# The two layer norms of an attention and MLP part taken per batch, in a kernel of 8 cores

## What was changed

`b_stats`, `b_pow`, `b_xn`, `rows_high` and `rows_low` take one batch (2 of the 4 tiles) per step instead of both, so each of them stands twice in the list, with the batch as its piece. The second norm's statistics of a batch wait for that batch's rows alone, and `gram` of a batch waits for that batch's split rows alone; `b_turn` still waits for both batches. The arithmetic is the same. The whole list of steps has a new order, with new PSUM banks, and the passes on zeros stand at other steps (the numbers in `KEEP_BUSY` sum to 74 pairs before and to 77 after).

```diff
 ORDER = [
...
-    ("high", 1, 3, 0), ("low", 1, 3, 0), ("f1", 1, 1, 0, 5), ("f1", 1, 1, 1, 0), ("head_out", 0, 0, 0),
-    ("head_out", 0, 0, 1), ("gelu", 1, 1, 0), ("f1", 1, 1, 2, 6), ("f1", 1, 1, 3, 4), ("b_stats", 0, 0, 0),
-    ("b_pow", 0, 0, 0), ("gelu", 1, 1, 1), ("f2", 1, 1, 0, 1), ("f2", 1, 1, 1), ("b_xn", 0, 0, 0),
-    ("b_turn", 0, 0, 0, 3), ("gelu", 1, 1, 2), ("gelu", 1, 1, 3), ("f2", 1, 1, 2), ("rows_high", 0, 0, 0),
-    ("rows_low", 0, 0, 0), ("b_high", 0, 0, 0), ("f2", 1, 1, 3), ("gram", 0, 0, 0, 7), ("gram_high", 0, 0, 0),
-    ("f2_out", 1, 1, 0), ("stats", 1, 4, 0), ("b_turn", 0, 0, 1, 2), ("gram", 0, 1, 0, 5), ("pow", 1, 4, 0),
-    ("gram_low", 0, 0, 0), ("t1", 0, 0, 0, 0, 6), ("t1", 0, 0, 1, 4, 1), ("t1_odd", 0, 0, 0), ("gram_high", 0, 1, 0),
...
+    ("head", 0, 0, 0, 7), ("head", 0, 0, 1, 1), ("high", 1, 3, 0), ("low", 1, 3, 0), ("f1", 1, 1, 0, 3),
+    ("f1", 1, 1, 1, 0), ("f1", 1, 1, 2, 5), ("f1", 1, 1, 3, 4), ("gelu", 1, 1, 0), ("f2", 1, 1, 0, 6),
+    ("head_out", 0, 0, 0), ("head_out", 0, 0, 1), ("b_stats", 0, 0, 0), ("b_stats", 0, 0, 1), ("gelu", 1, 1, 1),
+    ("b_pow", 0, 0, 0), ("gelu", 1, 1, 2), ("gelu", 1, 1, 3), ("b_pow", 0, 0, 1), ("b_xn", 0, 0, 0),
+    ("b_xn", 0, 0, 1), ("rows_high", 0, 0, 0), ("f2", 1, 1, 1), ("rows_high", 0, 0, 1), ("f2", 1, 1, 2),
+    ("f2", 1, 1, 3), ("rows_low", 0, 0, 0), ("rows_low", 0, 0, 1), ("gram", 0, 0, 0, 2), ("gram", 0, 1, 0, 7),
+    ("f2_out", 1, 1, 0), ("stats", 1, 4, 0), ("pow", 1, 4, 0), ("gram_high", 0, 0, 0), ("gram_low", 0, 0, 0),
+    ("b_turn", 0, 0, 0, 1), ("b_turn", 0, 0, 1, 3), ("t1", 0, 0, 0, 0, 5), ("t1", 0, 0, 1, 4, 6),
+    ("gram_high", 0, 1, 0), ("gram_low", 0, 1, 0), ("t1_even", 0, 0, 0), ("t1_even", 0, 0, 1), ("xn", 1, 4, 0),
...
 ]
-KEEP_BUSY = {("spread", 0, 0, 0): 6, ("look", 0, 0, 0): 1, ("kv_bias", 0, 0, 0): 3, ("kv", 0, 0, 0): 4,
-             ("kv", 0, 0, 1): 2, ("qk", 1, 0, 1): 4, ("unit", 0, 0, 0): 4, ("wo", 0, 0, 0): 2, ("sum", 1, 0, 0): 2,
-             ("unit", 1, 0, 0): 5, ("f2", 1, 0, 0): 1, ("turn_v", 0, 1, 0): 4, ("state", 1, 1, 0): 3,
-             ("sum", 1, 1, 0): 6, ("f1", 0, 1, 0): 4, ("turn", 0, 4, 0): 13, ("head", 0, 0, 0): 4,
-             ("f1", 1, 1, 1): 6}
+KEEP_BUSY = {("spread", 0, 0, 0): 5, ("spread", 1, 0, 0): 1, ("turn", 0, 0, 0): 3, ("kv", 0, 0, 0): 4,
+             ("conv", 1, 0, 0): 2, ("state", 1, 0, 0): 3, ("qk", 1, 0, 1): 1, ("sum", 1, 0, 0): 4,
+             ("turn", 0, 1, 0): 5, ("head_bias", 0, 0, 0): 4, ("q", 0, 1, 0): 1, ("gate", 0, 1, 0): 1,
+             ("kv", 1, 1, 0): 1, ("q", 1, 1, 0): 1, ("qk", 1, 1, 0): 5, ("qk", 1, 1, 1): 1, ("sum", 1, 1, 0): 5,
+             ("f1", 0, 1, 0): 7, ("turn", 0, 4, 0): 13, ("head", 0, 0, 0): 4, ("f1", 1, 1, 2): 6}
@@ -1329,6 +1331,10 @@
 
         return s == LAST[0] and b >= LAST[1] - 1
 
+    def of_batch(n):
+
+        return slice(n, J, NB)
+
     def wait_all(eng, reads):
 
         for signal, k in reads:
@@ -1352,8 +1358,10 @@
     def gpsimd(pool, step, s, b, n):
         if step == "b_pow":
 
-            pool.wait_ge(ln_step[s], 3 * b + 3)
-            pool.tensor_tensor(rstd[s][:], var[s][:], minus_half[:, 0:J], ALU.pow).then_inc(ln_rstd[s], 1)
+            tiles = of_batch(n)
+            pool.wait_ge(ln_step[s], 3 * (NB * b + n) + 3)
+            pool.tensor_tensor(rstd[s][:, tiles], var[s][:, tiles], minus_half[:, 0:C], ALU.pow)\
+                .then_inc(ln_rstd[s], 1)
 
         elif step == "w_low":
 
@@ -1364,9 +1372,12 @@
 
         elif step == "rows_high":
 
-            pool.wait_ge(xn_made[s], 1)
-            pool.sem_inc(passed)
-            pool.tensor_scalar(xns[s][0][:], xn[s][:], 1.0, 0.0, ALU.mult, ALU.add).then_inc(xn_high[s], 1)
+            tiles = of_batch(n)
+            pool.wait_ge(xn_made[s], n + 1)
+            if n == 0:
+                pool.sem_inc(passed)
+            pool.tensor_scalar(xns[s][0][:, tiles, :], xn[s][:, tiles, :], 1.0, 0.0, ALU.mult, ALU.add)\
+                .then_inc(xn_high[s], 1)
 
         elif step == "hid_low" and not low_on_vector(s, b):
 
@@ -1381,22 +1392,25 @@
             if b == 0:
                 dve.wait_ge(tower.h_made[s], 2)
             else:
-                dve.wait_ge(h_step[s], NB)
-            for j in range(J):
+                dve.wait_ge(h_step[s], n + 1)
+            k, tiles = 3 * (NB * b + n), range(n, J, NB)
+            for j in tiles:
                 ins = dve.bn_stats(stats[s][:, j, :], h[s][:, j, :])
             ins.then_inc(ln_step[s], 1)
-            dve.wait_ge(ln_step[s], 3 * b + 1)
-            dve.sem_inc(passed)
-            for j in range(J):
+            dve.wait_ge(ln_step[s], k + 1)
+            if n == 0:
+                dve.sem_inc(passed)
+            for j in tiles:
                 ins = dve.bn_aggr(mv[s][:, j, :], stats[s][:, j, :])
             ins.then_inc(ln_step[s], 1)
-            dve.wait_ge(ln_step[s], 3 * b + 2)
-            dve.tensor_scalar(var[s][:], mv[s][:, :, 1], EPS_LN_B, None, ALU.add).then_inc(ln_step[s], 1)
+            dve.wait_ge(ln_step[s], k + 2)
+            dve.tensor_scalar(var[s][:, of_batch(n)], mv[s][:, of_batch(n), 1], EPS_LN_B, None, ALU.add)\
+                .then_inc(ln_step[s], 1)
 
         elif step == "b_xn":
 
-            dve.wait_ge(ln_rstd[s], b + 1)
-            for j in range(J):
+            dve.wait_ge(ln_rstd[s], NB * b + n + 1)
+            for j in range(n, J, NB):
                 ins = dve.tensor_scalar(xn[s][:, j, :], h[s][:, j, :], mv[s][:, j, 0:1],
                                         rstd[s][:, j:j + 1], ALU.subtract, ALU.mult)
             ins.then_inc(xn_made[s], 1)
@@ -1409,8 +1423,10 @@
 
         elif step == "rows_low":
 
-            dve.wait_ge(xn_high[s], 1)
-            dve.tensor_tensor(xns[s][1][:], xn[s][:], xns[s][0][:].bitcast(F32), ALU.subtract)\
+            tiles = of_batch(n)
+            dve.wait_ge(xn_high[s], n + 1)
+            dve.tensor_tensor(xns[s][1][:, tiles, :], xn[s][:, tiles, :], xns[s][0][:, tiles, :].bitcast(F32),
+                              ALU.subtract)\
                 .then_inc(xn_low[s], 1)
 
         elif step == "gram_low":
@@ -1573,7 +1589,7 @@
     def tensor(pe, step, s, b, n):
         if step == "b_turn":
 
-            pe.wait_ge(xn_made[s], b + 1)
+            pe.wait_ge(xn_made[s], NB * b + NB)
             out = claim(pe, "b_xT", s, b, n)
             for j in range(J):
                 ins = pe.transpose(out[:, P * j:P * j + P], xn[s][:, j, P * n:P * n + P], ident)
@@ -1581,7 +1597,7 @@
 
         elif step == "gram":
 
-            pe.wait_ge(xn_low[s], 1)
+            pe.wait_ge(xn_low[s], b + 1)
             out = claim(pe, "gram", s, b)
             for k in range(KC):
                 for c in range(C):
```

More of the change, by code:

```diff
@@ L67 @@
[L67 to L86, removed]
@@ L102 @@
[L102 to L111, removed]
@@ L162 @@
[L162 to L165 removed]
+    ("kv_high", 0, 0, 0), ("ids", 0, 0, 0), ("ids", 1, 0, 0), ("spread", 0, 0, 0, 0), ("spread", 1, 0, 0, 1),
@@ new lines @@
+    ("hot", 0, 0, 0), ("look", 0, 0, 0, 2), ("hot", 1, 0, 0), ("embed", 0, 0, 0), ("stats", 0, 0, 0),
+    ("pow", 0, 0, 0), ("kv_bias", 0, 0, 0, 3), ("kv_add", 0, 0, 0), ("xn", 0, 0, 0), ("look", 1, 0, 0, 4),
+    ("turn", 0, 0, 0, 5), ("kv_low", 0, 0, 0), ("embed", 1, 0, 0), ("q_high", 0, 0, 0), ("high", 0, 0, 0),
+    ("q_bias", 0, 0, 0, 6), ("low", 0, 0, 0), ("q_low", 0, 0, 0), ("kv", 0, 0, 0, 7), ("kv", 0, 0, 1, 0),
+    ("stats", 1, 0, 0), ("q", 0, 0, 0, 1), ("kv_out", 0, 0, 0), ("pow", 1, 0, 0), ("q_add", 0, 0, 0),
@@ new lines @@
+    ("q_parts", 0, 0, 0), ("xn", 1, 0, 0), ("f1_bias", 0, 0, 0, 2), ("q_out", 0, 0, 0), ("kv_out", 0, 0, 1),
+    ("turn", 1, 0, 0, 3), ("high", 1, 0, 0), ("conv", 0, 0, 0, 4, 5), ("conv", 0, 0, 1), ("low", 1, 0, 0),
+    ("biases_high", 0, 0, 0), ("gate_spread", 0, 0, 0), ("f1_high", 0, 0, 0), ("kv", 1, 0, 0, 7), ("kv", 1, 0, 1, 6),
+    ("biases_low", 0, 0, 0), ("kv_out", 1, 0, 0), ("kv_out", 1, 0, 1), ("conv_out", 0, 0, 0), ("conv_out", 0, 0, 1),
+    ("turn_v", 0, 0, 0, 0), ("vT_out", 0, 0, 0), ("conv", 1, 0, 0, 1, 3), ("gate", 0, 0, 0, 4), ("f1_low", 0, 0, 0),
@@ new lines @@
+    ("conv", 1, 0, 1), ("qk", 0, 0, 0, 5, 7, 6, 0), ("conv_out", 1, 0, 0), ("conv_out", 1, 0, 1),
+    ("gate_mul", 0, 0, 0), ("f1_add", 0, 0, 0), ("qk", 0, 0, 1, 4, 2, 1, 3), ("gated", 0, 0, 0), ("mask", 0, 0, 0),
+    ("turn_v", 1, 0, 0, 0), ("state", 0, 0, 0, 5), ("mask", 0, 0, 1), ("w_high", 0, 0, 0), ("q", 1, 0, 0, 3),
+    ("vT_out", 1, 0, 0), ("gate", 1, 0, 0, 7), ("av", 0, 0, 0, 6), ("av", 0, 0, 1), ("av", 0, 0, 2), ("av", 0, 0, 3),
+    ("state_low", 0, 0, 0), ("apply", 0, 0, 0), ("q_out", 1, 0, 0), ("gate_mul", 1, 0, 0),
@@ new lines @@
+    ("qk", 1, 0, 0, 0, 4, 2, 1), ("norm", 0, 0, 0), ("sum", 0, 0, 0, 3), ("gated", 1, 0, 0), ("mask", 1, 0, 0),
+    ("state", 1, 0, 0, 7), ("floor", 0, 0, 0), ("chain", 0, 0, 0), ("qk", 1, 0, 1, 6, 0, 1, 5), ("unit", 0, 0, 0, 4),
```

(73 more changed lines are left out.)

78 lines of the change are left out of this document (9 added, 69 removed).

## What the kernel has to compute

```python
def _layernorm(x, axis=-1, eps=1e-05):
    m = jnp.mean(x, axis=axis, keepdims=True)
    v = jnp.var(x, axis=axis, keepdims=True)
    return (x - m) / jnp.sqrt(v + eps)

def _L0_attn_ref(x, W_q, W_k, W_v, W_o):            # 16 heads of 64
    q = (x @ W_q.T).reshape(B, S, H, Dk)            # k and v likewise
    kv = jnp.einsum('bshd,bshe->bhde', k, v)        # no softmax, no mask
    attn = jnp.einsum('bshd,bhde->bshe', q, kv) * scale
    return attn.reshape(B, S, H * Dk) @ W_o.T

def _L0_ffn_ref(x, w_gate, w_up, w_down):           # integer weights, hidden width 768
    h = jax.nn.silu(x @ wg.T) * (x @ wu.T)
    return h @ wd.T

h = _L0_tok_ref(tokens, ...)                        # (32, 256, 256)
h = h + _L0_attn_ref(_layernorm(h), W_q, W_k, W_v, W_o)
h = h + _L0_ffn_ref(_layernorm(h), w_gate, w_up, w_down)
```

## Baseline

| | before |
|---|---|
| median of 3 runs | 250.83 us (250.07 to 251.0) |
| the profiled execution's own time | 250.75 us |
| span of its slowest core | 248.9 us (cores 246.3 to 248.9) |
| TensorE matmuls busy | 236.3 us (95%), granted clock 0.994 to 1.000 of full speed |
| VectorE busy | 149.0 us (60%) |
| ScalarE busy | 98.1 us (39%) |
| GpSimd busy | 45.7 us (18%) |
| chain that ended last, by engine | TensorE 79%, VectorE 12%, issue 3%, GpSimd 2%, ScalarE 2% |

### Its profile

The page is one execution under the profiler, slowest core; times in us unless marked ns, Lnnn a source line. Parts: engine busy times, 40 slices in busy tenths (PEclk is TensorE's granted clock), DMA queues, the critical chain, the costliest instruction groups (busy, mean ns, idle before and its releaser), DMA issues.

```text
span 248.9 us, 5592 instructions; the slowest of 8 cores (246.3 to 248.9 us)
## 1 busy us (share of the span) xinstructions
PE 236.3 (95%) x2260; PEld 209.4 (84%) x2260; DVE 149.0 (60%) x407; ACT 98.1 (39%) x190; POOL 45.7 (18%) x46
## 2 busy tenths in 40 slices
...
DMA packets 3706, 11.85 MB, mean 48 GB/s; under 512 B 353, under 2 KB 1761, under 8 KB 3042
## 3 DMA queue, kind: packets, MB, share of 16 engines
...
## 4 chain that ended last, share of the span: by engine, by line
PE 79%; DVE 12%; issue 3%; POOL 2%; ACT 2%; DVEq 0%; ACTq 0%; POOLq 0%
PE ps L1671 9%; PE ps L1565 8%; PE ps L1566 8%; PE ps L1567 8%; PE ps L1152 5%; PE ps L1686 4%; PE ps L1727 4%; PE ps L1616 3%; PE ps L1632 3%; PE ps L1015 3%; PE ps L897 3%; POOL rstd L544 2%; PE ps L1070 2%; PE ps L899 2%; PE ps L898 2%
## 5 line engine op out<-in xcount | busy, mean ns | idle before, releaser
L1727 PE MATMUL ps<-zeros 128*128 128x128 f32 x148 | 21.6, 293 | 1.3 <-DVE ones L555 1.3
L1727 PEld LDWEIGHTS ps<-zeros 128*128 128x128 f32 x148 | 19.6, 204 | 2.6 <-DVE ones L555 1.3
L544 POOL TENSOR_TENSOR rstd<-var,minus_half 128x4 f32<-128x4 f32 x10 | 10.1, 1012 | 61.6 <-DVE var L643 61.6
L1375 POOL TENSOR_TENSOR hids_low<-hid,hids_high 128x512 fp32r<-128x512 f32 x10 | 12.8, 1296 | 35.0 <-ACT hids_high L1554 35.0
L823 ACT ACTIVATE xn<-x,shift,rstd 128x128 f32<-128x128 f32 x20 | 8.7, 485 | 20.5 <-DVE shift L649 20.3
L1152 PE MATMUL ps<-w_f,wide 128*128 128x128 f32 x128 | 15.8, 275 | 0.0
L1152 PEld LDWEIGHTS ps<-w_f,wide 128*128 128x128 f32 x128 | 15.3, 192 | 0.4 <-issue 0.2
L1458 DVE TENSOR_TENSOR hid<-silu,ps 128x512 f32<-128x512 f32 (+1 forms) x13 | 8.1, 642 | 12.4 <-POOL hids_low L1375 5.4
L724 DVE TENSOR_TENSOR att<-ps,masks 128x512 f32<-128x512 f32 x24 | 15.0, 682 | 0.4 <-PE ps L1070 0.4
L1356 POOL TENSOR_TENSOR brstd<-bvar,minus_half 128x4 f32<-128x4 f32 x4 | 4.0, 1012 | 57.3 <-DVE bvar L1394 57.3
L892 ACT ACTIVATE wide<-ps,columns 128x512 f32<-128x512 f32 x16 | 10.9, 687 | 7.5 <-PE ps L899 7.5
...
## 6 DMA issues: line engine op xcount, KB each, us to landing
...
```

The source lines that it names most:

```text
L544: pool.tensor_tensor(rstd[s][:], var[s][:], minus_half[:], ALU.pow)\
L1375: pool.tensor_tensor(hids[1][:, halves, :], hid[:, half, :], hids[0][:, halves, :].bitcast(F32), ALU.subtract).then_inc(hid_low[s], 1)
L1727: pe.matmul(bank(*name)[:, 0:P], zeros[:], zeros[:], start=True, stop=True)
```

## Expected

The prediction took TensorE to bound the kernel where the two norms stand. It summed 250.8 + 0.9 (added passes on zeros) - 1.9 (idle time won back) = 249.8 us, range 247.4 to 252.3.

## Timing with the edit

New time over old: 1.0041, so close to no change.

The changed kernel takes 251.76 us (median of 10 runs, 251.02 to 252.22) where the kernel before takes 250.75 us beside it. The ratio is 1.0041 [1.0025, 1.0058] (in brackets a 95% interval), thus about 1.0 us more. The profiled execution of after took 251.02 us with a span of 249.3 us; that of before took 250.75 us with 248.9 us.

The account below looks back on a forecast made before the run.

Parts of the forecast that it names:

- GpSimd's added work costs nothing: In the norms' stage: the added powers run on GpSimd, 4.43 us busy of 22, and cost nothing.
- a new order put at nothing: Whole list of steps: same products in a new order; only added passes and idle time won back got a size.
- the 1.9 us to be won back: TensorE, 100 to 128 us: Gram products after the MLP win back 1 to 2 of 2.4 us idle; summed as -1.9.
- The 0.9 us for the added passes: Passes on zeros, 74 to 77 pairs: +0.9 us where TensorE could have worked, nothing where it waits.
- TensorE is full from 128 us on: 128 to 150 and 196 to 222 us: matmuls busy throughout, so a norm ending earlier shortens no wait.
- 2.5 us had been estimated: First norm of the first stream: first batch ready some 2.5 us earlier, mostly buying freedom of order and no time.
- The rival of the prediction: Tower's two layers: longer VectorE chains, TensorE waits 1 us more, added passes in the chain; 252.6 us, slower 0.22.

## Looking back

### Why the prediction was wrong

The prediction was 249.8 us, from 250.8 + 0.9 − 1.9: three more pairs of passes on zeros would cost 0.9 us, and an order with the Gram products behind the MLP would win back 1.9 us of TensorE's waiting between 100 and 128 us. GpSimd's added instructions and the new order of the first 16 us were put at nothing. The measured time is 251.76 us, inside the range but on the other side, 0.4% slower.

**The main cause of the loss is that both ends of the kernel got longer, by some 0.4 us with the split norms (the end) and by some 0.6 us with the new order of the first steps (the start).** The kernel before with the split norms alone, in its old order, took 251.09 us, 1.0017 [1.0005, 1.0029]; with the new order of the first 16 us alone it took 250.98 us, 1.0023 [1.0013, 1.0034]. Together they make the 1.0041 of the change, within their intervals. From the first product on normalised rows to the last product of the kernel the changed kernel takes 227.9 us and the kernel before 227.8 us.

**At the end the step that failed is that GpSimd's added work costs nothing.** That was read from GpSimd's busy time in the stage of the norms, and there it holds. But with the norms split, GpSimd has six more recorded instructions, and takes 0.43 to 0.44 us instead of 0.08 us, on all 8 cores, from one of its two last semaphore steps to the other, for which the whole block waits (the last wait of SyncE, the engine that closes the kernel, is 0.5 us where it was 0.2). Eight further instructions at the end of GpSimd's list, which do no work, put that wait back to 0.2 us and brought the ratio from 1.0041 to 1.0017 [1.0005, 1.0029]. Not all of these 0.6 us is the end's, as executions with a late core (below) also became rarer, 4 of 12 instead of 6 of 10; between the executions without a late core the gain is 0.25 us. The same gap of 0.43 us then lay 9 us before the end, in time in which the other engines don't wait for GpSimd, and one more instruction transfer of 8 KB was recorded beside it, inside the span. That the loss comes and goes with the length of that list is shown. That it is the wait for the next block of instructions is not: each such transfer is recorded as beginning 0.7 to 1.0 us behind the late step. The Trainium skill, "Runtime: NRT & Kernel Launch", section "Instruction fetch mechanics", says that a sequencer fetches its next block over its own queue while it executes, and that crossing a boundary is mostly hidden. The traces agree on the queue: the eight steps on GpSimd moved the last transfer of one instruction queue from 249.41 to 240.78 us. If the gap is such a crossing, its 0.36 us were not hidden where they stood at the block's end.

**At the start the step that failed is a new order put at nothing.** Two things can be seen in the timed runs. No core is early any more: 0 of 80 have a span under 247.6 us with the new start alone, where 104 of 456 of the kernel before have. The passes on zeros at the very beginning (5 pairs and 1 where 6 stood) decide that, with 0 of 96 when they alone are moved, but moved alone in the kernel before they took 250.91 us, 1.0005 [0.9997, 1.0014], so they account for little. And single cores are late. In 3 of 10 executions of the kernel before with only the new start a core has a span of 249.4 to 249.9 us, and in 6 of 10 of the changed kernel one of 249.9 to 250.4 us; of the kernel before none of 456 cores has 249.4 us or more. Those six executions took 251.68 to 252.22 us, the other four 251.02 to 251.21 us. The latest core's granted clock over its span is 0.999 or 1.000 in all six, so no fall of the clock made it late. A clock that came up later than on the other cores stays a rival, as that mean doesn't count the stretch before the first rise: core 3 of the kernel before, whose clock came up at 9.68 us, has 0.999 too. What fits as well is the second stream's look-up (TensorE's passes that fetch its embedding rows), which now stands behind the sums of the first weights, and these wait for the weights to land. The timeline of TensorE on core 4 of the changed kernel:

```profile
10.17 1.86 PE L943 MATMUL ps<-raw_kvq,columns 128*128 128x256 f32 x4 [0.48 <-DMA raw_kvq<-in_raw_kvq]
11.86 1.95 PE L933 MATMUL ps<-embed,hot 128*128 128x128 f32 x16
13.65 0.83 PE L1743 MATMUL ps<-zeros 128*128 128x128 f32 x6
14.32 0.60 PE L982 MATMUL ps<-columns,xn 128*128 128x128 f32 x4
```

There the sums wait 0.48 us for the transfer (they wait for it on 2 of the 8 cores, and on none in the kernel before), and the transpose at 14.32 us has no wait left in front of it: whatever is late before it makes it late. On core 3 of the kernel before the transpose starts at 14.19 us, after a wait of 0.76 us that would have taken up a late transfer. In the profiled execution of the changed kernel the slowest core lost nothing at its start (first product at 16.46 us, 16.50 us before), so this part shows in the timed runs alone. That the look-up's place is the cause is argued, not shown: putting the look-up alone back took 251.58 us, as it moved the sums behind it and VectorE's work with them, and with the look-up, the first passes on zeros and GpSimd's end all mended 2 of 12 executions still had a late core. No execution with a late core of the changed kernel was profiled.

**The term that the prediction mis-sized most is the 1.9 us to be won back.** Between 100 and 128 us TensorE's idle time fell only from 2.40 to 2.08 us, and the first Gram product started at 131.85 us, where it had started at 131.89 us. The prediction took the idle time of the stretch to lie at the first norm, which begins at 124.61 us. It lay ahead of it: 1.39 of the 2.40 us is one wait at 119.71 us of a transpose for rows that VectorE normalises, the same 1.39 us stands in the changed kernel, and from 124 to 132 us TensorE is busy throughout in both.

**The 0.9 us for the added passes were wrong too.** They came to 1.1 us over the whole span, but in the tower, where 1.45 us were added, TensorE's idle time fell by 1.15 us. The two wrong terms nearly cancel: the body costs nothing and wins nothing.

**Right was** that TensorE is full from 128 us on, so that a norm that ends earlier buys no time: the first batch's rows were ready at 130.03 us and TensorE came to them 1.8 us later. They were 1.7 us earlier than the 131.75 us of the kernel before, where 2.5 us had been estimated.

**The rival of the prediction, longer chains in the tower's two layers, did not happen.** It was given as 252.6 us, though 250.8 + 0.9 + 1 is 252.7. TensorE's idle time in the tower fell from 5.08 to 3.93 us instead. With eight idle steps at GpSimd's end, the look-up and the first passes on zeros put back, and the split and nearly all of the new order still in, the kernel took 250.82 us beside 250.85 us for the kernel before, 1.0008 [0.999, 1.0027]. So what is left to the tower and the last part is at most 0.27%, and the difference that could be measured arose in the first 16 us and behind the last product.
